# Attention's output product in plain fp32 in place of three fp32r products, in a fused ViT block

## The edit

`pT` and `v` are kept as fp32: ScalarE copies them out of PSUM as before, but into one fp32 tile each, and the 32 subtractions that made `pT_lo` and `v_lo` on VectorE are gone. The product is four plain fp32 matmuls an image where it was four `mm3`. What waited for the split now waits for the copy. Unused tiles keep the memory layout.

```diff
-            ("pT_hi", [P, R, NQ], f32r), ("pT_lo", [P, R, NQ], f32r), ("prob", [P, 2, R, NT], f32),
+            ("pT", [P, R, NQ], f32), ("pT_gap", [P, R, NQ], f32), ("prob", [P, 2, R, NT], f32),
...
-            ("v_hi", [P, 2, R, D], f32r), ("v_lo", [P, 2, R, D], f32r),
+            ("v", [P, 2, R, D], f32), ("v_gap", [P, 2, R, D], f32),
...
             def attn_out(g, b, comb):
                 n, k = g * G + b, b % 2
-                pe.wait_ge(pT_split, n + 1)
-                pe.wait_ge(v_split, n + 1)
+                pe.wait_ge(pT_copied, n + 1)
+                pe.wait_ge(v_copied, n + 1)
...
-                        m = mm3(o[:, r * D:(r + 1) * D], pT_hi[:, r2, r * P:(r + 1) * P],
-                                pT_lo[:, r2, r * P:(r + 1) * P], v_hi[:, k, r2, :], v_lo[:, k, r2, :],
-                                r2 == 0, r2 == R - 1)
+                        m = nc.tensor.matmul(o[:, r * D:(r + 1) * D], pT[:, r2, r * P:(r + 1) * P],
+                                             v[:, k, r2, :], start=r2 == 0, stop=r2 == R - 1)
...
-                copy(v_hi[:, k, :, :], bank(2).rearrange("p (r n) -> p r n", r=R)).then_inc(v_rounded, 1)
+                copy(v[:, k, :, :], bank(2).rearrange("p (r n) -> p r n", r=R)).then_inc(v_copied, 1)
...
-                copy(pT_hi[:, :, :], pT_bank(b, comb).rearrange("p (r n) -> p r n", r=R)).then_inc(pT_rounded, 1)
+                copy(pT[:, :, :], pT_bank(b, comb).rearrange("p (r n) -> p r n", r=R)).then_inc(pT_copied, 1)
...
-            def attn_v(g, b):
-                k = b % 2
-                dve.wait_ge(v_rounded, g * G + b + 1)
-                lo(v_lo[:, k, :, :], bank(2).rearrange("p (r n) -> p r n", r=R), v_hi[:, k, :, :])\
-                    .then_inc(v_split, 1)
...
-            def attn_pT(g, b, comb):
-                dve.wait_ge(pT_rounded, g * G + b + 1)
-                lo(pT_lo[:, :, :], pT_bank(b, comb).rearrange("p (r n) -> p r n", r=R), pT_hi[:, :, :]).then_inc(pT_split, 1)
...
                 attn_rinv(g, 0, link)
-                attn_pT(g, 0, True)
                 comb_fin(prev, 0, True)
```

More of the change, by code:

```diff
@@ L104, in vit_tower @@
             ("first_p", [P, 2, R * D], f32), ("x_p", [P, CH, R * D], f32), ("acc_s", [P, 2, 2, R * D], f32))
-        pT_hi, pT_lo, prob, fin = phase(
-            ("pT_hi", [P, R, NQ], f32r), ("pT_lo", [P, R, NQ], f32r), ("prob", [P, 2, R, NT], f32),
+        pT, _, prob, fin = phase(
+            ("pT", [P, R, NQ], f32), ("pT_gap", [P, R, NQ], f32), ("prob", [P, 2, R, NT], f32),
             ("fin", [P, 2, R, D], f32))
@@ L159, in vit_tower @@
                 ("csumc", [P, 1], f32), ("cexpT", [P, E], f32))
-        xhat, xT_hi, xT_lo, _, g_hi, g_lo, v_hi, v_lo, masked, sm, oT, base, fcls = phase(
+        xhat, xT_hi, xT_lo, _, g_hi, g_lo, v, _, masked, sm, oT, base, fcls = phase(
             ("xhat", [P, 2, R, D], f32), ("xT_hi", [P, 2, C, NT], f32r), ("xT_lo", [P, 2, C, NT], f32r),
@@ L263, in vit_tower @@
         v_ready = sem("v_ready")
-        v_rounded = sem("v_rounded")
-        v_split = sem("v_split")
+        v_copied = sem("v_copied")
         scores_ready = sem("scores_ready")
@@ L273, in vit_tower @@
         pT_ready = sem("pT_ready")
-        pT_rounded = sem("pT_rounded")
-        pT_split = sem("pT_split")
+        pT_copied = sem("pT_copied")
         attn_ready = sem("attn_ready")
@@ L625, in attn_xT @@
                 if comb and b >= 2:
-                    pe.wait_ge(pT_split, n - 1)
+                    pe.wait_ge(pT_copied, n - 1)
                 if not comb and b >= 2:
@@ L649, in attn_v @@
                 if b >= 1:
-                    pe.wait_ge(v_split, n)
+                    pe.wait_ge(v_copied, n)
                 for r in range(R):
@@ L723, in disp_lT @@
                 if i == 0:
-                    pe.wait_ge(v_split, (g + 1) * G)
-                    pe.wait_ge(pT_split, (g + 1) * G)
+                    pe.wait_ge(v_copied, (g + 1) * G)
+                    pe.wait_ge(pT_copied, (g + 1) * G)
                 for a in range(HE):
@@ L1858, in attention_first @@
                 attn_g(0, 0)
-                attn_v(0, 0)
                 attn_xhat(0, 2, link)
@@ L1863, in attention_first @@
                         attn_rinv(0, b - 1, link)
-                        attn_pT(0, b - 1, False)
                     attn_mask(0, b, link)
@@ L1876, in attention_first @@
                         disp_vars(0, 0)
-                    if b < G - 1:
-                        attn_v(0, b + 1)
                     if b < G - 2:
@@ L1883, in attention_first @@
                 attn_rinv(0, G - 1, link)
-                attn_pT(0, G - 1, False)
                 disp_y(0, 1)
@@ L1910, in comb_attention @@
                 comb_cT(prev, 1, 1, True)
-                attn_v(g, 0)
                 comb_cT(prev, 1, 2, True)
@@ L1921, in comb_attention @@
                 attn_res(g, 0, link, prev)
-                attn_v(g, 1)
                 attn_stats(g, 0, link)
                 attn_rinv(g, 1, link)
-                attn_pT(g, 1, True)
                 attn_g(g, 2)
@@ L1934, in comb_attention @@
                 attn_res(g, 1, link, prev)
-                attn_v(g, 2)
                 attn_rinv(g, 2, link)
-                attn_pT(g, 2, True)
                 attn_g(g, 3)
@@ L1943, in comb_attention @@
                 attn_mask(g, 3, link)
-                attn_v(g, 3)
                 comb_cT(prev, 3, 0, True)
@@ L1950, in comb_attention @@
                 attn_rinv(g, 3, link)
-                attn_pT(g, 3, True)
                 comb_cT(prev, 3, 2, True)
```

## What the kernel has to compute

```python
def attn(x, WQ, WK, WV):                       # x: (16, 257, 256), after a layernorm
    q, k, v = x @ WQ.T, x @ WK.T, x @ WV.T
    scores = q @ k.T * SCALE
    masked = where(tril(scores) == 0, -inf, scores)
    attn = softmax(masked)
    return attn @ v                            # einsum('bst,btv->bsv')
h = h + attn(layernorm(h))
h = h + soft_moe(layernorm(h))                 # 8 experts, 128 slots each, hidden size 1024
```

## Baseline

| | before |
|---|---|
| median of three runs | 1402.39 us |
| the profiled execution, its own time | 1398.83 us |
| span of its trace | 1397.0 us |
| TensorE matmuls, busy | 1311.6 us (94%), 8149 records |
| TensorE weight loads, busy | 1130.0 us (81%) |
| VectorE, busy | 960.0 us (69%), 1873 instructions |
| ScalarE, busy | 824.7 us (59%) |
| mean granted TensorE clock | 0.988 |

### Profiler output for the unedited kernel

The page is one execution under the profiler, slowest core; times in us unless marked ns, Lnnn a source line. Parts: engine busy times, 40 slices in busy tenths (PEclk is TensorE's granted clock), DMA queues, the critical chain, the costliest instruction groups (busy, mean ns, idle before and its releaser), DMA issues.

```text
span 1397.0 us, 24499 instructions
## 1 busy us (share of the span) xinstructions
PE 1311.6 (94%) x8149; PEld 1130.0 (81%) x8149; DVE 960.0 (69%) x1873; ACT 824.7 (59%) x1653; POOL 393.1 (28%) x315
## 2 busy tenths in 40 slices
PE   5877999999989999999989999999998999999998
PEld 4776678888889678888879767888888866888898
DVE  6767767777866876778777676787786676344443
ACT  3145876565545786556555677565554588555542
POOL 0002125444301214434401213454410212444420
PEclk9989999999999999999999999999999999999999
DMA  4000024343200014434200003443400001333310
GB/s 159 24 1 1 1 78 124 115 131 113 72 9 16 9 31 129 131 113 137 92 8 10 15 1 120 126 122 113 125 27 16 17 0 56 111 94 100 96 41 31
DMA packets 90385, 94.81 MB, mean 68 GB/s; under 512 B 6804, under 2 KB 82120, under 8 KB 90312
## 3 DMA queue, kind: packets, MB, share of 16 engines
q1 hardware_dynamic: 90312, 93.90, 21.9%
HBM read 86.03 MB, written 4.21 MB: 65 GB/s over the span
## 4 chain that ended last, share of the span: by engine, by line
PE 73%; DVE 15%; ACT 5%; issue 4%; DMA 1%; SPq 1%; POOL 0%; DVEq 0%; ACTq 0%; POOLq 0%
PE ps L528 21%; PE ps L530 20%; PE ps L529 20%; PE ps L757 5%; PE ps L533 5%; DVE ps L1465 2%; PE ps L547 2%; DVE cT_lo L1418 2%; DVE dT L1754 1%; DMA xrow<-in_x_dram 1%; ACT dT L1169 1%; DVE fin L1816 1%; DVE hres L1670 1%; DVE hT_lo L1418 1%; DVE w_hi L1778 0%
## 5 line engine op out<-in xcount | busy, mean ns | idle before, releaser
L528 PE MATMUL ps<-w_hi,hT_lo 128*128 128x256 f32 x1024 | 294.0, 287 | 9.3 <-DVE hT_lo L1418 6.0
L530 PE MATMUL ps<-w_hi,hT_hi 128*128 128x256 f32 x1024 | 289.6, 283 | 0.0
L529 PE MATMUL ps<-w_lo,hT_hi 128*128 128x256 f32 x1024 | 289.2, 282 | 0.0
L1198 ACT ACTIVATE ps<-ps,b1T 128x512 f32<-128x512 f32 x256 | 168.0, 656 | 115.7 <-PE ps L530 115.6
L481 POOL TENSOR_TENSOR w_lo<-w_in,w_hi 128x512 fp32r<-128x512 f32 x128 | 165.1, 1291 | 250.1 <-ACT w_hi L1011 250.1
L486 POOL TENSOR_TENSOR w_lo<-w_in,w_hi 128x512 fp32r<-128x512 f32 x128 | 165.7, 1295 | 239.8 <-DVE w_hi L1778 239.8
L1418 DVE TENSOR_TENSOR hT_lo<-ps,hT_hi 128x512 fp32r<-128x512 f32 x256 | 173.8, 687 | 80.9 <-ACT hT_hi L1011 71.9
L528 PEld LDWEIGHTS ps<-w_hi,hT_lo 128*128 128x128 f32 x1024 | 195.1, 191 | 34.7 <-DVE eo_f L1785 11.1
L528 PE MATMUL ps<-slot_hi,w_lo 128*128 (+3 forms) x536 | 209.8, 391 | 0.0
L530 PE MATMUL ps<-slot_hi,w_hi 128*128 (+3 forms) x536 | 207.1, 386 | 0.0
L529 PE MATMUL ps<-slot_lo,w_hi 128*128 (+3 forms) x536 | 206.1, 385 | 0.0
(11 more groups left out here) (276 smaller groups left out, 2630.3 us busy)
## 6 DMA issues: line engine op xcount, KB each, us to landing
w_in<-in_L_ffn_w_dram SPq DMA_DIRECT2D x256, 256.0 KB, 2.7
xrow<-in_x_dram SPq DMA_DIRECT2D x14, 768.0 KB, 5.0
b_b<-in_L_ffn_b_dram SPq DMA_DIRECT2D x32, 128.0 KB, 3.0
out_dram<-fin SPq DMA_DIRECT2D x16, 256.0 KB, 2.0
gray<-gray SPq DMA_DIRECT2D x28, 112.0 KB, 2.3
x_p<-in_x_dram SPq DMA_DIRECT2D x2, 768.0 KB, 4.7
sn_n<-n_L_ffn_slot_embeds_dram SPq DMA_DIRECT2D x1, 1024.0 KB, 9.4
gray<-gray SPq DMA_DIRECT2D x28, 15.0 KB, 2.1
```

Source lines behind the costliest of these rows:

```text
L528: nc.tensor.matmul(o, w_lo, x_hi, start=first, stop=False, skip_group_check=shared)
L529: nc.tensor.matmul(o, w_hi, x_lo, start=False, stop=False, skip_group_check=shared)
L530: return nc.tensor.matmul(o, w_hi, x_hi, start=False, stop=last, skip_group_check=shared)
L1198: nc.scalar.activation(bank(k), bank(k), ACT.Gelu, bias=b1T[:, bass.ds(e * J + j, 1)])\
```

## Forecast, written ahead of the run

TensorE was taken to set the pace where the change acts; 5.3 us of dearer product against 5.1 us of shorter waits gave a forecast of 1402.6 us, range 1399.0 to 1406.5 us.

## On the chip

Change in run time: -0.24%.

The change made the kernel a little faster: a median of 1398.95 us (1396.73 to 1400.54, 8 runs) against 1402.27 us (1398.98 to 1404.67, 8 runs); the ratio is 0.9976 with a 95% interval of 0.9964 to 0.9987, that is 1.8 to 5.0 us less. The profiled execution took 1399.37 us (span 1397.6 us). The one of before (1398.83 us) was shorter than any of the eight timed runs, so the two spans, 1397.0 and 1397.6 us, don't show the difference. One run of the kernel before, taken beside the experiments, took 6189.69 us and is left out of every comparison.

The account below looks back on a forecast made before the run.

Parts of the forecast that it names:

- 5.3 us of dearer product: TensorE, all 16 images: four fp32 matmuls replacing twelve fp32r cost 0.33 us more an image, three quarters in the merged stages.
- 5.1 us of shorter waits: TensorE's waits in merged stages and first attention: shorter by 5.1 us together through VectorE's 32 fewer subtractions of 0.68 us.
- no change that counts: Whole kernel: gain and price nearly cancel, 1402.6 us; chance 0.57 of staying within 0.2%.
- The final sum: Each merged stage: without pT_lo directly ahead, the sum starts about 0.6 us earlier, 1.8 us over three stages.
- later splits: Merged stages: splits after the final sum come earlier, an estimated allowance of 0.3 us a stage.
- 0.7 from pT_lo: First attention: about 0.7 us of TensorE's 1.4 us wait for pT_lo should go.
- 1.2 from y: First attention: about 1.2 us of TensorE's 2.2 us wait for y, behind two removed subtractions, should go.
- 0.5 from xT_lo: First attention: shorter waits of TensorE for xT_lo may give 0.5 us.
- The way to slower: VectorE's shortened list only meets ScalarE's copies and TensorE's order: whole 5.3 us stays, 1407.7 us; slower by over 0.2%: 0.25.

## Looking back

### Why the prediction was wrong

The prediction set 5.3 us of dearer product against 5.1 us of shorter waits and forecast 1402.6 us, no change that counts, with 1399.0 us as the lower end of its range; measured were 1398.95 us and a ratio of 0.9976 (0.9964 to 0.9987). Both terms came out too large, the price (1.4 instead of 5.3 us at equal clock) by more than the gain (2.9 instead of 5.1 us).

**The main cause.** The kernel is faster because the 32 subtractions taken from VectorE shorten waits on TensorE's path while most of what the fp32 product costs is taken up by other waits. With the subtractions alone taken out, the kernel's ratio to before was 0.9962 (0.9946 to 0.9978), at equal granted clock 2.9 ± 0.8 us less; with the fp32 product alone it was 1.0003 (0.9987 to 1.0018), at equal clock 1.4 ± 0.7 us more. The two together give -1.5 us, and the whole change measured -2.0 ± 0.8 us at equal clock. (Equal clock means that a line fitted through all runs, time against the mean granted clock of TensorE, has been taken out.)

**The step that failed** is the price: "each of 16 images costs TensorE about 0.33 us more, 5.3 us in all, three quarters of it in the merged stages, where TensorE hardly waits". The cost of one product was right: eight records took 1.73 us in the chain that ended last, against 1.40 us for the twelve before. That it all lands on the end was not: with the fp32 product alone the kernel lost 1.4 ± 0.7 us at equal clock. A merged stage should have paid 1.3 us, and the second one, as its trace shows, paid 0.46 us: when TensorE comes later to a wait, the wait is shorter, and the small ones behind the products took up 0.35 us (the probabilities, 0.56 to 0.21 us) and 0.38 us (the two for yT_lo, 0.29 to 0.11 us and 0.20 us to none). In the first attention, up to the transposes of y, the price was 0.34 us (19.71 us instead of 19.37 us for the same work with the fp32 product alone) instead of 1.0 us for the three products on the way. The fourth product, behind y, was paid in full: from there to the dispatch's first product it took 20.60 us (122.20 to 142.80 us) instead of 20.25 us (117.85 to 138.09 us), with the same mean clock of 0.92, and the waits for yT_lo on the way stayed at 0.98 and 1.85 us. With the other two merged stages taken as the second, three stages and the first attention make 3 × 0.46 + 0.34 + 0.35 = 2.1 us, at the upper end of the 1.4 ± 0.7 us measured. Hardly any waiting is still enough where the added work is as small as the waits.

**The gain in the merged stages.** The final sum was to start 0.6 us earlier; TensorE's wait for it went from 2.96 to 2.46 us, so 0.5 us a stage. The 0.3 us a stage allowed for later splits did not come: with the subtractions alone taken out, the waits for yT_lo stayed at 0.5 us. Gain (0.5 us) and price (0.46 us) nearly cancel there; the forecast had them at 0.9 and 1.3 us: with the change in the merged stages only, the kernel stood 0.3 ± 0.7 us under before at equal clock.

**The gain in the first attention.** 2.4 us were forecast: 0.7 from pT_lo, 1.2 from y, 0.5 from xT_lo. The wait for pT_lo did shrink from 1.41 to 0.69 us, and one of the waits for xT_lo (0.71 us) went away, while another grew from 0.71 to 1.04 us, so 0.4 us there. The wait for y did not shrink by 1.2 us (2.25 to 2.12 us): TensorE came earlier too, and in the trace VectorE gave part of its lead back, 1.9 us, where three small instructions ahead of y lasted until a sum on GpSimd ended. Measured up to y, taking the subtractions alone out gave 1.5 us (17.86 instead of 19.37 us), and the whole change 0.92 us. With 0.5 us from each of the three merged stages, and if nothing is lost behind y, that makes 3.0 us for the subtractions, in line with the 2.9 ± 0.8 us measured.

**Where the net gain arose is open.** With the change in the first attention only the kernel stood 0.9 ± 0.7 us under before at equal clock, and with the change in the merged stages only 0.3 ± 0.7 us, which points to the first attention. But there the traces of these two kernels, at equal clock, differ by 0.9 us up to y and by only 0.3 us at the dispatch's first product, and a merged stage gained nothing that can be read. So the traces place only a part of the 2.0 ± 0.8 us, and intervals as wide as the parts themselves don't place the rest.

**The way to slower** that was named, that the shortened list only meets other waits and the whole 5.3 us stays, is ruled out: with the product alone made dearer at most 2.5 us were lost, though every residual was still made and waited for.

**The range.** The measured median lies 0.05 us under the range's lower end, while the eight runs scatter from 1396.73 to 1400.54 us; on which side of that end it fell is luck. The direction is not: a gain of 1.8 to 5.0 us was measured where none was forecast.

### What to carry to other kernels

A dearer instruction on a nearly full engine costs its price less the waits that follow it: add up the small waits behind it, as far as they end with another engine's work that doesn't itself wait for the dearer one. Here 1.3 us a merged stage became 0.46 us, while the last product of the first attention, with nothing behind it that gave way, cost its full 0.35 us. Work taken from a list that another engine waits on is worth only the part that stands ahead of a wait and isn't given back on the way, here 2.9 ± 0.8 us out of 22 us of subtractions. Differences of 0.2% are to be compared at equal granted clock, with both parts of a change also run apart.

### What the runs showed of the hardware

**Plain fp32 against fp32r.** A 128x256 product with fp32 operands is two records of 0.216 us each, 0.43 us (eight records in 1.73 us), and one with fp32r operands 0.117 us (twelve in 1.40 us), so a plain product costs 3.7 fp32r ones and more than the three that stand in for it. The Trainium skill ("FP8 and Floating Point Precision", TensorE Precision Notes) gives true FP32 four passes through the array, the products of each operand's high and low part; the trace's ratio of 3.7 is near that four.

**A clock that moves single runs.** By estimate a mean clock lower by 0.001 is 2.8 us more of the span at 1.2 instead of 2.4 GHz (0.001 × 1397 us / 0.5), which would cost a TensorE that never waits 1.4 us; the runs show 1.12 us. The Trainium skill ("TensorE: Matmul & The Clock Gate", Part 1: The HAM clock gate) says that the clock is halved unless recent activity releases it, and that the same kernel meets this differently from run to run; the traces agree, as from 386 to 390 us, for the same work, the clock was 1.00 of full speed in the one before and 0.64 in the one after.

**VectorE held by GpSimd.** The sixteen small instructions that negate the row maximum took 168 to 170 ns before, and up to 1112 ns after (rows of the tile: duration min/median/max). Before:

```profile
L1646 DVE TENSOR_SCALAR negm<-mx x16: 168/169/170, 94.8 to 1089.5; 128x2 f32<-128x2 f32 x16
```

After:

```profile
L1637 DVE TENSOR_SCALAR negm<-mx x16: 169/170/1112, 94.3 to 1090.1; 128x2 f32<-128x2 f32 x16
```

In the timeline after, 112 to 118.5 us, the longest of them starts inside GpSimd's sum and ends with it, at 114.83 and 114.81 us:

```profile
113.55 1.26 POOL L471 TENSOR_TENSOR base<-base,edge 128x512 f32<-128x512 f32 x1 [5.20 <-ACT base L1008]
113.72 1.11 DVE L1637 TENSOR_SCALAR negm<-mx 128x2 f32<-128x2 f32 x1
```

The other two long ones of the first attention end in the same way, 0.03 us behind a sum of GpSimd, and so do all three in each of the two other kernels without residuals there. Before, GpSimd's sum had ended ahead of the instruction at each of the last three images (101.77 and 102.03 us at the second), and the first met none. Two such meetings in the first attention (0.96 and 1.11 us instead of 0.17) and a third of 0.33 us took some 1.9 us of VectorE's time there, and they stand ahead of y, which came 1.1 us earlier from the span's start (115.95 instead of 117.06 us). No run took these meetings away, so what they cost the kernel is not shown. The Trainium skill ("SBUF — State Buffer", SBUF: two separate sides) describes a pair of ports that VectorE and GpSimd share as a lock, held for the whole instruction by whichever started first, where VectorE runs in a mode that takes both its ports or reads two inputs from SBUF. The ends of the two instructions, 0.02 us apart, agree with such a lock; the mode in which VectorE ran is not shown.
